# A gated graph network on one core: the state as z h - (z-1) n for every item, and another order of the ramp

## The chip, the cores and the metric

One core of a Trainium2 chip. The metric is the device time of one execution in microseconds; a profile gives the span from the first to the last instruction of one execution, which is a little shorter.

## The reference

64 graphs of 128 nodes and 128 channels, float32. x is normalised over its channels and cut at zero, then five layers of a gated graph convolution follow, with a weight of each layer's own and one GRU for all of them:

```
h = relu(layernorm(x))
for l in range(5):
    m   = h @ weight[l]                 # 128 x 128
    agg = A^T m,  A = (adj != 0)        # per graph, 128 x 128
    r = sigmoid(i_r + h_r);  z = sigmoid(i_z + h_z)     # i = agg @ w_ih.T + b_ih, h = h @ w_hh.T + b_hh
    n = tanh(i_n + r * h_n)
    h = (1 - z) * n + z * h
out = x + h * mask
```

## The kernel before

**Tiles.** Four graphs form a group, so there are 16 groups, and a tile is 128 partitions by 512 columns: channels by 4 x 128 nodes. An item is one layer of one group; there are 80. weight[l] and w_ih are multiplied into one matrix v[l] at the start. Each float32 operand of a matmul is split into two float16 parts, high and low (`hT_hl`, `agg_hl`, `v_hl`, `whh_hl`), and a product is three matmuls of 512 columns (`product`, L370 to L374).

**Order of items.** `item_order` (L28) interleaves the groups, at least four items apart: the first are (0,0) (1,0) (2,0) (3,0) (4,0) (0,1) (5,0) (1,1) (2,1) (6,0) (0,2) as (group, layer). Items are numbered k = 0 to 79 (`LAST`).

**TensorE**, step k: `from_h(k)` (nine matmuls into ps_z, ps_r and ps_hn), `aggregate(k+1)` (eight of 128 columns into ps_agg), `from_agg(k)` (nine into ps_r, ps_in, ps_z). `from_h(k)` of layer 0 waits for the transposed h0 of its group; the others for the low part of h. z has a ring of three banks; the z product of item k waits for `zdiff(k-3)`.

**ScalarE**: `agg_high`, `sigmoid_r`, `h_high`, `sigmoid_z` (in place, in the z bank), `tanh` (into n_sb, a ring of two). **VectorE**: `agg_low`, `rhn` (r times h_n, L714), `pre_n` (plus i_n, L720), `zdiff` (z d, L726), and the results, statistics and edge matrices. **GpSimd**: `difference` (d = h - n, L978), `update` (h = n + z d, L984), `h_low` (L991), `h0` (L970) and `root_of_variance` (L949). Only the last two items have z h - (z-1) n: `old_part` on GpSimd (L1049), `new_part` on VectorE (L773).

**SyncE** issues all loads, stores and the transposes by DMA: `turn_h0` (L268) for the first layer, `turn_h` (L273) for the others, each waiting for the low part that it transposes. A load of x or adj is 256 KB; `load_adj(g)` from group 6 on waits for an edge matrix six groups back.

**What sets the order.** Up to step 7 every engine's order is written out by hand: SP at L321 to L339, ScalarE at L577 to L646, VectorE at L842 to L905, GpSimd at L994 to L1039. From step 8 (`RAMP`) loops run, for VectorE:

```
agg_low(step + 1); rhn(step); pre_n(step); zdiff(step - 1)
then nat_low, v_low, result(step - 2), normalise, edge_matrix, statistics where due
```

Every engine takes its instructions in that order, and each waits for the semaphores of its operands. SP's plan from there on is sorted by due steps (L312 to L320). Twenty transposes warm TensorE up, and `keep_clock` (L455) fills with sixteen more while the first group is prepared.

Of the kernel before, what the change touches and what calls it, by code (L numbers as in the profile page):

```python
# [5 lines left out]
ALU = mybir.AluOpType  # L6
# [4 lines left out]
P = 128  # L11
# [52 lines left out]
def gnn_kernel(nc, x, adj, mask, weight_t, w_ih_t, w_hh_t, b_ih, b_hh, out):  # L64
# [23 lines left out]
    with ExitStack() as ctx:  # L88
# [30 lines left out]
        left, z_left = sb("left", [P, COLS]), ring("z_left", 2, [P, COLS])  # L119
# [4 lines left out]
        ADJ_RING, NAT0_RING, NAT_RING, STAT_RING, Z_RING = 6, 3, 4, 8, 3  # L124
# [8 lines left out]
        r_sb, t_sb, n_sb, d_sb = (ring(name, 2, [P, COLS]) for name in "rtnd")  # L133
# [8 lines left out]
        ps_z = [bank(f"ps_z{i}") for i in range(Z_RING)]  # L142
# [31 lines left out]
        diff_ready, zdiff_ready, h_ready = sem("diff_ready"), sem("zdiff_ready"), sem("h_ready")  # L174
# [32 lines left out]
        V_BANKS = [ps_in, ps_z[1], ps_z[2], ps_r, ps_z[0]]  # L207
# [23 lines left out]
        N_BANKS = [ps_x, ps_agg, ps_z[(LAST - 1) % Z_RING]]  # L231


        def out_bank(k):
            return {LAST - 2: ps_agg, LAST - 1: ps_z[(LAST - 2) % Z_RING]}.get(k, ps_x)
# [19 lines left out]
        def _(sp):  # L255
# [67 lines left out]
            sp.dma_start(whh[:, :], w_hh_t).then_inc(whh_loaded, DMA)  # L323
            load_adj(0)
            load_x(2)
            load_x(3)
            load_adj(1)
            turn_h0(0)
            load_x(4)
            load_adj(2)  # L330
            load_adj(3)
            turn_h0(1)
            load_adj(4)
            load(5)
            turn_h0(2)
            turn_h0(3)
            load_x(6)
            turn_h0(4)
            load_adj(6)  # L339
# [12 lines left out]
        def _(pe):  # L352
# [23 lines left out]
            def from_h(k):  # L376
# [11 lines left out]
                if k >= Z_RING:  # L388
                    pe.wait_ge(zdiff_ready, k - Z_RING + 1)
# [27 lines left out]
            def output(k):  # L417
                g = ORDER[k][0]
                pe.wait_ge(h_ready, k + 1)
                if k == LAST - 1:  # L420
                    pe.wait_ge(zdiff_ready, LAST - 1)
                elif k == LAST - 2:
                    pe.wait_ge(agg_lo_ready, ITEMS)
                else:
                    take_x_bank(pe, "out", k)
# [7 lines left out]
            def output_last():  # L433
# [9 lines left out]
                for i in range(2):  # L443
                    pe.wait_ge(old_ready, 2 + i)
# [4 lines left out]
                    pe.wait_ge(new_ready, 2 + i)  # L449
# [40 lines left out]
        def _(act):  # L490
# [28 lines left out]
            def sigmoid_z(k):  # L519
                z = ps_z[k % Z_RING]  # L520
                act.wait_ge(z_done, k + 1)
                to = z_left[k - LAST + 1] if k >= LAST - 1 else z
                nc.scalar.activation(to[:, :], z[:, :], ACT.Sigmoid, bias=bsum[:, 1:2],  # L523
                                     scale=unscale[:, 0:1]).then_inc(z_ready, 1)

            def tanh(k):
                act.wait_ge(pre_n_ready, k + 1)
                if k >= 2:
                    act.wait_ge(h_ready, k - 1)
                if k == LAST - 1:  # L530
                    act.wait_ge(z_ready, LAST)
                n = n_sb[k % 2] if k < LAST - 1 else N_BANKS[2]
                nc.scalar.activation(n[:, :], t_sb[k % 2][:, :], ACT.Tanh, bias=bih[:, 2:3],  # L533
# [15 lines left out]
            def last_tanh(i):  # L549
                act.wait_ge(last_pre, i + 1)  # L550
                act.wait_ge(y_ready, i + 1)
# [21 lines left out]

            def square(i, t, at, n):
# [18 lines left out]
            act.wait_ge(scale_ready, 1)  # L593
            nc.scalar.activation(whh_hl[:, HI, :], whh[:, :], ACT.Copy, scale=scale[:, 0:1]).then_inc(whh_hi_ready, 1)
            nat_high(1)
            v_copy(4)
            v_high(0)
            agg_high(0)
            act_normalise(2)
            v_high(1)  # L600
# [41 lines left out]
            agg_high(8)
# [461 lines left out]
```

## Time and profile before

| | us |
|---|---|
| median of three runs | 372.62 |
| lowest, highest | 372.42, 373.43 |
| the profiled execution's own time | 373.32 |
| its span | 371.5 |

The profile shows one execution. Busy time on TensorE is modelled, since its matmuls overlap: start times are the surer reading. PE is TensorE, PEld its weight loads, DVE is VectorE, ACT is ScalarE, POOL is GpSimd, SP is SyncE. Where a wait is named, the trace gives what ended it. A row of the timeline has the start, the duration, the engine, line and operation, the tile written and those read, and the idle time before it.

### The profile page before, as it was taken

Reading aid. Unit: us, or ns where it says so; the run is one execution under the profiler, and the core shown is the slowest. Engines: PE = TensorE matmul, PEld = TensorE weight load, DVE = VectorE, ACT = ScalarE, POOL = GpSimd, SP = SyncE. Lnnn points to the kernel's source line nnn. Section 1 sums busy time; section 2 is a strip of 40 time slices with the busy share of each in tenths; the row PEclk is TensorE's granted clock in tenths of the full one; section 3 lists DMA queues with packets and bytes.
Section 4 is the critical chain, followed back from the end, with each engine's and each line's share of the span. In section 5 each row is a group of like instructions: output and inputs, shape, how many; then the busy total and the mean of one; then the engine's idle time right before and its main releaser. Section 6 shows DMA issues by size and latency. Waiting matters only on the chain.

```text
span 371.5 us, 6544 instructions
## 1 busy us (share of the span) xinstructions
PE 362.4 (98%) x2158; PEld 187.3 (50%) x2158; DVE 301.7 (81%) x593; ACT 286.3 (77%) x442; POOL 314.3 (85%) x291
## 2 busy tenths in 40 slices
PE   7899999999999999999999999999999999999995
PEld 6544445455555545555554555555555555555553
DVE  4999888888778998989879797798775767668785
ACT  3998786888878778787887777778777777877773
POOL 3689999999899898899898898898798687877674
PEclk9999999999999999999999999999999999999999
DMA  8776835586665373764725936538083347734163
GB/s 233 156 173 142 144 60 78 98 171 106 126 62 103 76 128 63 140 117 106 140 40 117 131 66 104 68 44 155 8 132 62 60 84 100 127 59 84 31 85 114
DMA packets 163777, 37.99 MB, mean 102 GB/s; under 512 B 144928, under 2 KB 163616, under 8 KB 163744
## 3 DMA queue, kind: packets, MB, share of 16 engines
q1 hardware_dynamic: 162640, 36.79, 55.1%
q10 hardware_dynamic: 1104, 0.79, 0.7%
q8 instruction: 17, 0.28, 0.3%
q14 instruction: 16, 0.13, 0.2%
HBM read 12.40 MB, written 4.19 MB: 45 GB/s over the span
## 4 chain that ended last, share of the span: by engine, by line
PE 70%; POOL 11%; DVE 10%; issue 4%; DMA 3%; ACT 2%; DVEq 0%; SPq 0%; ACTq 0%; POOLq 0%
PE ps_r L374 7%; PE ps_r L372 7%; PE ps_r L373 7%; PE ps_z L374 7%; PE ps_z L372 7%; PE ps_z L373 7%; PE ps_hn L372 4%; PE ps_agg L366 4%; PE ps_agg L367 4%; PE ps_hn L374 4%; PE ps_hn L373 4%; PE ps_in L374 3%; PE ps_in L373 3%; PE ps_in L372 3%; POOL d L978 3%
## 5 line engine op out<-in xcount | busy, mean ns | idle before, releaser
L984 POOL TENSOR_TENSOR hT<-n,d 128x512 f32<-128x512 f32 x78 | 99.5, 1275 | 35.2 <-DVE d L726 35.1
L978 POOL TENSOR_TENSOR d<-hT,n 128x512 f32<-128x512 f32 x78 | 101.0, 1295 | 0.0
L706 DVE TENSOR_TENSOR agg_hl<-ps_agg,agg_hl 128x512 f16<-128x512 f32 x80 | 54.8, 685 | 41.1 <-ACT agg_hl L509 40.4
L533 ACT ACTIVATE n<-t,bih,unscale 128x512 f32<-128x512 f32 x78 | 63.4, 812 | 31.0 <-DVE t L720 29.6
L991 POOL TENSOR_TENSOR hT_hl<-hT,hT_hl 128x512 f16<-128x512 f32 x64 | 74.1, 1158 | 3.7 <-ACT hT_hl L559 3.4
L516 ACT ACTIVATE r<-ps_r,bsum,unscale 128x512 f32<-128x512 f32 x80 | 62.3, 779 | 5.4 <-PE ps_r L374 1.1
L714 DVE SCALAR_TENSOR_TENSOR t<-ps_hn,bhn,r 128x512 f32<-128x512 f32 x80 | 59.7, 746 | 6.5 <-ACT r L516 5.5
L523 ACT ACTIVATE ps_z<-ps_z,bsum,unscale 128x512 f32<-128x512 f32 x78 | 58.4, 749 | 6.7 <-PE ps_z L374 6.2
L509 ACT CAST agg_hl<-ps_agg 128x512 f16<-128x512 f32 x80 | 46.6, 583 | 21.8 <-PE ps_agg L367 21.5
L720 DVE TENSOR_TENSOR t<-ps_in,t 128x512 f32<-128x512 f32 x79 | 54.6, 691 | 7.8
L726 DVE TENSOR_TENSOR d<-ps_z,d 128x512 f32<-128x512 f32 x78 | 53.1, 681 | 2.7 <-POOL d L978 2.6
L559 ACT CAST hT_hl<-hT 128x512 f16<-128x512 f32 x64 | 39.0, 610 | 7.8 <-POOL hT L984 7.7
L366 PE MATMUL ps_agg<-edges,nat 128*128 128x128 f16 x320 | 44.3, 219 | 0.3 <-DMA nat<-hT_hl 0.2
L367 PE MATMUL ps_agg<-edges,nat 128*128 128x128 f16 x320 | 44.3, 219 | 0.0
L366 PEld LDWEIGHTS ps_agg<-edges,nat 128*128 128x128 f16 x320 | 31.3, 98 | 10.6 <-issue 1.0
L367 PEld LDWEIGHTS ps_agg<-edges,nat 128*128 128x128 f16 x320 | 31.3, 98 | 9.0
L372 PE MATMUL ps_z<-hT_hl,whh_hl 128*128 128x512 f16 x80 | 30.3, 379 | 1.8 <-DMA hT_hl<-nat 1.8
L372 PE MATMUL ps_hn<-hT_hl,whh_hl 128*128 128x512 f16 x80 | 30.4, 380 | 0.6 <-DVE t L714 0.5
L372 PE MATMUL ps_r<-hT_hl,whh_hl 128*128 128x512 f16 x80 | 30.3, 379 | 0.0
L373 PE MATMUL ps_z<-hT_hl,whh_hl 128*128 128x512 f16 x80 | 30.3, 379 | 0.0
L374 PE MATMUL ps_z<-hT_hl,whh_hl 128*128 128x512 f16 x80 | 30.3, 379 | 0.0
L373 PE MATMUL ps_r<-hT_hl,whh_hl 128*128 128x512 f16 x80 | 30.3, 379 | 0.0
(132 smaller groups left out, 708.4 us busy)
## 6 DMA issues: line engine op xcount, KB each, us to landing
x_in<-in_x SPq DMA_DIRECT2D x16, 256.0 KB, 3.2
adj_in<-in_adj SPq DMA_DIRECT2D x16, 256.0 KB, 3.8
x_block<-in_x SPq DMA_DIRECT2D x48, 64.0 KB, 2.4
out<-x_block SPq DMA_DIRECT2D x48, 64.0 KB, 2.0
nat<-hT_hl SPq DMA_TRANSPOSE x64, 3.3
out<-x_in SPq DMA_DIRECT2D x2, 256.0 KB, 2.3
wt<-in_weight_t ACTq DMA_DIRECT2D x1, 320.0 KB, 5.3
hT_hl<-nat SPq DMA_TRANSPOSE x16, 3.3
```

The lines of the kernel that those rows point to most:

```text
L366: nc.tensor.matmul(graph(ps_agg, b), src[:, b, :], graph(edges[g], b), start=True, stop=False)
L367: last = nc.tensor.matmul(graph(ps_agg, b), src[:, GRAPHS + b, :], graph(edges[g], b), start=False, stop=True)
L372: nc.tensor.matmul(ps[:, :], w_hi, hl[:, HI, :], start=start, stop=False)
L373: nc.tensor.matmul(ps[:, :], w_lo, hl[:, HI, :], start=False, stop=False)
L374: return nc.tensor.matmul(ps[:, :], w_hi, hl[:, LO, :], start=False, stop=stop)
L516: nc.scalar.activation(r_sb[k % 2][:, :], ps_r[:, :], ACT.Sigmoid, bias=bsum[:, 0:1], scale=unscale[:, 0:1]).then_inc(r_ready, 1)
L523: nc.scalar.activation(to[:, :], z[:, :], ACT.Sigmoid, bias=bsum[:, 1:2], scale=unscale[:, 0:1]).then_inc(z_ready, 1)
L533: nc.scalar.activation(n[:, :], t_sb[k % 2][:, :], ACT.Tanh, bias=bih[:, 2:3], scale=unscale[:, 0:1]).then_inc(n_ready, 1)
L714: nc.vector.scalar_tensor_tensor(out=t_sb[k % 2][:, :], in0=ps_hn[:, :], scalar=bhn[:, 0:1], in1=r_sb[k % 2][:, :], op0=ALU.add, op1=ALU.m ...
L978: nc.gpsimd.tensor_tensor(d_sb[k % 2][:, :], hT[g][:, :], n_sb[k % 2][:, :], ALU.subtract).then_inc(diff_ready, 1)
L984: nc.gpsimd.tensor_tensor(hT[g][:, :], n_sb[k % 2][:, :], d_sb[k % 2][:, :], ALU.add).then_inc(h_ready, 1)
L991: nc.gpsimd.tensor_tensor(hT_hl[g][:, LO, :], hT[g][:, :], hT_hl[g][:, HI, :], ALU.subtract).then_inc(h_lo_ready, 1)
```

## The change

- Every item is computed as z h - (z-1) n. `sigmoid_z` writes z to SBUF (a ring of four) instead of its bank; `old_part` on GpSimd multiplies z into h as soon as z is there; `tanh` writes n to one PSUM bank, `ps_n`; `new_part` on VectorE makes (z-1) n; `update` on GpSimd subtracts.
- The z banks go from three to two; the z product of item k waits for the sigmoid of item k-2.
- In the loop, `new_part(step - 1)` stands between `rhn(step)` and `pre_n(step)`, where `zdiff` stood behind `pre_n`.
- The hand-written orders of the ramp are new on all four engines. SP now also issues x6, adj2, x5 and adj6 ahead of the first transpose.

The diff, leading blanks cut; "..." marks what is left out.

```
-left, z_left = sb("left", [P, COLS]), ring("z_left", 2, [P, COLS])
+left = sb("left", [P, COLS])
-ADJ_RING, NAT0_RING, NAT_RING, STAT_RING, Z_RING = 6, 3, 4, 8, 3
+ADJ_RING, NAT0_RING, NAT_RING, STAT_RING, Z_RING, Z_SB = 6, 3, 4, 8, 2, 4
...
-r_sb, t_sb, n_sb, d_sb = (ring(name, 2, [P, COLS]) for name in "rtnd")
+r_sb, t_sb, d_sb = (ring(name, 2, [P, COLS]) for name in "rtd")
+z_sb = ring("z", Z_SB, [P, COLS])
...
-ps_z = [bank(f"ps_z{i}") for i in range(Z_RING)]
+ps_z, ps_n = [bank(f"ps_z{i}") for i in range(Z_RING)], bank("ps_n")
...
-diff_ready, zdiff_ready, h_ready = sem("diff_ready"), sem("zdiff_ready"), sem("h_ready")
+h_ready = sem("h_ready")
...
-V_BANKS = [ps_in, ps_z[1], ps_z[2], ps_r, ps_z[0]]
+V_BANKS = [ps_in, ps_z[1], ps_n, ps_r, ps_z[0]]
...
-N_BANKS = [ps_x, ps_agg, ps_z[(LAST - 1) % Z_RING]]
+N_BANKS = [ps_n, ps_agg]
 def out_bank(k):
-    return {LAST - 2: ps_agg, LAST - 1: ps_z[(LAST - 2) % Z_RING]}.get(k, ps_x)
+    return {LAST - 2: ps_agg, LAST - 1: ps_z[(LAST - 1) % Z_RING]}.get(k, ps_x)
...
     load_x(0)
     load_x(1)
+    load_x(3)
     load_adj(0)
     load_x(2)
-    load_x(3)
     load_adj(1)
+    load_x(6)
+    load_adj(2)
+    load_x(5)
+    load_adj(6)
     turn_h0(0)
     load_x(4)
-    load_adj(2)
+    turn_h0(1)
     load_adj(3)
-    turn_h0(1)
+    turn_h0(2)
     load_adj(4)
-    load(5)
-    turn_h0(2)
     turn_h0(3)
-    load_x(6)
+    load_adj(5)
     turn_h0(4)
-    load_adj(6)
...
         if k >= Z_RING:
-            pe.wait_ge(zdiff_ready, k - Z_RING + 1)
+            pe.wait_ge(z_ready, k - Z_RING + 1)
...
         if k == LAST - 1:
-            pe.wait_ge(zdiff_ready, LAST - 1)
+            pe.wait_ge(z_ready, LAST)
...
-            pe.wait_ge(old_ready, 2 + i)
+            pe.wait_ge(old_ready, ITEMS + i)
-            pe.wait_ge(new_ready, 2 + i)
+            pe.wait_ge(new_ready, ITEMS + i)
...
     def sigmoid_z(k):
-        to = z_left[k - LAST + 1] if k >= LAST - 1 else z
-        nc.scalar.activation(to[:, :], z[:, :], ACT.Sigmoid, bias=bsum[:, 1:2],
+        if k >= Z_SB:
+            act.wait_ge(h_ready, k - Z_SB + 1)
+        nc.scalar.activation(z_sb[k % Z_SB][:, :], z[:, :], ACT.Sigmoid, bias=bsum[:, 1:2],
     def tanh(k):
-        if k >= 2:
-            act.wait_ge(h_ready, k - 1)
-        if k == LAST - 1:
-            act.wait_ge(z_ready, LAST)
-        n = n_sb[k % 2] if k < LAST - 1 else N_BANKS[2]
-        nc.scalar.activation(n[:, :], t_sb[k % 2][:, :], ACT.Tanh, bias=bih[:, 2:3],
+        if k >= 1:
+            act.wait_ge(new_ready, k)
+        else:
+            act.wait_ge(v_raw_ready, 1)
+        nc.scalar.activation(ps_n[:, :], t_sb[k % 2][:, :], ACT.Tanh, bias=bih[:, 2:3],
...
     def last_tanh(i):
-        act.wait_ge(y_ready, i + 1)
+        if i == 0:
+            act.wait_ge(new_ready, LAST)
+        else:
+            act.wait_ge(y_ready, 2)
...
+    def whh_high():
+        act.wait_ge(scale_ready, 1)
+        nc.scalar.activation(whh_hl[:, HI, :], whh[:, :], ACT.Copy, scale=scale[:, 0:1]).then_inc(whh_hi_ready, 1)
...
     v_copy(2)
     v_copy(3)
     act_normalise(1)
-    act.wait_ge(scale_ready, 1)
-    nc.scalar.activation(whh_hl[:, HI, :], whh[:, :], ACT.Copy, scale=scale[:, 0:1]).then_inc(whh_hi_ready, 1)
+    whh_high()
     nat_high(1)
     v_copy(4)
     v_high(0)
+    v_high(1)
     agg_high(0)
     act_normalise(2)
-    v_high(1)
     nat_high(2)
     agg_high(1)
     sigmoid_r(0)
     act_normalise(3)
     nat_high(3)
-    v_high(2)
+    sigmoid_z(0)
     tanh(0)
     sigmoid_r(1)
     agg_high(2)
+    sigmoid_z(1)
     act_normalise(4)
-    sigmoid_z(0)
+    agg_high(3)
     nat_high(4)
-    agg_high(3)
     sigmoid_r(2)
+    h_high(0)
+    sigmoid_z(2)
     tanh(1)
-    sigmoid_z(1)
-    h_high(0)
+    sigmoid_r(3)
+    agg_high(4)
+    nat_high(5)
+    sigmoid_z(3)
     tanh(2)
-    sigmoid_z(2)
-    agg_high(4)
-    sigmoid_r(3)
     h_high(1)
-    nat_high(5)
     tanh(3)
+    sigmoid_r(4)
     agg_high(5)
-    sigmoid_r(4)
-    sigmoid_z(3)
-    tanh(4)
     h_high(2)
     sigmoid_z(4)
+    h_high(3)
     agg_high(6)
     sigmoid_r(5)
-    h_high(3)
+    v_high(2)
+    tanh(4)
+    nat_high(6)
     sigmoid_z(5)
     tanh(5)
-    nat_high(6)
-    agg_high(7)
     sigmoid_r(6)
     h_high(4)
+    agg_high(7)
     sigmoid_z(6)
     tanh(6)
+    sigmoid_r(7)
     agg_high(8)
-    sigmoid_r(7)
     h_high(5)
     sigmoid_z(7)
     tanh(7)
...
-    def zdiff(k):
-        dve.wait_ge(diff_ready, k + 1)
+    def new_part(k):
         dve.wait_ge(z_ready, k + 1)
-        nc.vector.tensor_tensor(d_sb[k % 2][:, :], ps_z[k % Z_RING][:, :], d_sb[k % 2][:, :],
-                                ALU.mult).then_inc(zdiff_ready, 1)
+        dve.wait_ge(n_ready, k + 1)
+        if k >= 2:
+            dve.wait_ge(h_ready, k - 1)
+        nc.vector.scalar_tensor_tensor(out=d_sb[k % 2][:, :], in0=z_sb[k % Z_SB][:, :], scalar=1.0,
+                                       in1=ps_n[:, :], op0=ALU.subtract, op1=ALU.mult).then_inc(new_ready, 1)
...
-    def new_next_to_last():
-        dve.wait_ge(n_ready, LAST)
-        new_part(LAST - 1, N_BANKS[2], slice(0, COLS))
     def last_new(i):
+        h = HALVES[i]
+        dve.wait_ge(z_ready, ITEMS)
-        new_part(LAST, N_BANKS[i], HALVES[i])
+        dve.wait_ge(h_ready, LAST - 1)
+        nc.vector.scalar_tensor_tensor(out=d_sb[LAST % 2][:, h], in0=z_sb[LAST % Z_SB][:, h], scalar=1.0,
+                                       in1=N_BANKS[i][:, h], op0=ALU.subtract, op1=ALU.mult).then_inc(new_ready, 1)
...
     nat_low(0)
     statistics(2)
-    weight_unscale()
-    edge_matrix(1)
+    statistics(3)
     whh_low()
     nat_low(1)
-    statistics(3)
+    v_low(0)
+    edge_matrix(1)
     agg_low(0)
-    v_low(0)
     edge_matrix(2)
+    weight_unscale()
     v_low(1)
     nat_low(2)
     statistics(4)
     rhn(0)
     agg_low(1)
+    edge_matrix(3)
     pre_n(0)
     nat_low(3)
     statistics(5)
     rhn(1)
     agg_low(2)
-    edge_matrix(3)
+    new_part(0)
+    pre_n(1)
+    statistics(6)
+    nat_low(4)
+    rhn(2)
     edge_matrix(4)
-    pre_n(1)
-    zdiff(0)
-    nat_low(4)
     agg_low(3)
-    rhn(2)
     pre_n(2)
+    new_part(1)
     normalise(5)
-    zdiff(1)
-    statistics(6)
     rhn(3)
     agg_low(4)
     pre_n(3)
+    new_part(2)
     edge_matrix(5)
-    zdiff(2)
     nat_low(5)
+    new_part(3)
+    rhn(4)
     agg_low(5)
-    rhn(4)
     pre_n(4)
+    normalise(6)
+    edge_matrix(6)
+    rhn(5)
+    agg_low(6)
+    new_part(4)
+    pre_n(5)
     statistics(7)
-    zdiff(3)
-    agg_low(6)
-    rhn(5)
-    pre_n(5)
-    normalise(6)
-    zdiff(4)
+    rhn(6)
     agg_low(7)
-    rhn(6)
+    new_part(5)
+    pre_n(6)
     nat_low(6)
-    pre_n(6)
-    zdiff(5)
-    edge_matrix(6)
-    agg_low(8)
+    new_part(6)
     rhn(7)
     pre_n(7)
-    zdiff(6)
+    agg_low(8)
     for step in range(RAMP, ITEMS):
         if step + 1 < ITEMS:
             agg_low(step + 1)
         if step == LAST:
-            new_next_to_last()
+            new_part(LAST - 1)
...
         if step == LAST - 1:
-            zdiff(step - 1)
+            new_part(step - 1)
         if step < LAST:
             rhn(step)
+        if step < LAST - 1:
+            new_part(step - 1)
+        if step < LAST:
             pre_n(step)
         if step == LAST - 1:
             result_masked()
-        if step < LAST - 1:
-            zdiff(step - 1)
...
-    def difference(k):
+    def old_part(k, c=slice(0, COLS)):
-        pool.wait_ge(n_ready, k + 1)
+        pool.wait_ge(z_ready, k + 1)
-        nc.gpsimd.tensor_tensor(d_sb[k % 2][:, :], hT[g][:, :], n_sb[k % 2][:, :],
-                                ALU.subtract).then_inc(diff_ready, 1)
+        nc.gpsimd.tensor_tensor(hT[g][:, c], z_sb[k % Z_SB][:, c], hT[g][:, c], ALU.mult).then_inc(old_ready, 1)
     def update(k):
-        g = ORDER[k][0]
-        pool.wait_ge(zdiff_ready, k + 1)
-        nc.gpsimd.tensor_tensor(hT[g][:, :], n_sb[k % 2][:, :], d_sb[k % 2][:, :],
-                                ALU.add).then_inc(h_ready, 1)
+        h = hT[ORDER[k][0]]
+        pool.wait_ge(old_ready, k + 1)
+        pool.wait_ge(new_ready, k + 1)
+        nc.gpsimd.tensor_tensor(h[:, :], h[:, :], d_sb[k % 2][:, :], ALU.subtract).then_inc(h_ready, 1)
...
     root_of_variance(2)
+    h0(0)
     root_of_variance(3)
-    h0(0)
     h0(1)
     root_of_variance(4)
+    old_part(0)
     h0(2)
-    difference(0)
     root_of_variance(5)
+    old_part(1)
+    update(0)
+    root_of_variance(6)
+    h_low(0)
+    old_part(2)
     h0(3)
-    update(0)
-    difference(1)
-    h_low(0)
-    difference(2)
     update(1)
-    root_of_variance(6)
+    old_part(3)
+    update(2)
     h_low(1)
-    h0(4)
-    update(2)
-    difference(3)
-    difference(4)
     update(3)
     h_low(2)
+    h_low(3)
+    h0(4)
+    old_part(4)
+    update(4)
     h0(5)
-    difference(5)
-    update(4)
-    h_low(3)
+    old_part(5)
+    old_part(6)
+    update(5)
     h_low(4)
-    update(5)
-    difference(6)
     h_low(5)
+    old_part(7)
     update(6)
-    difference(7)
+    root_of_variance(7)
     h_low(6)
-    root_of_variance(7)
...
     for step in range(RAMP, ITEMS):
+        update(step - 1)
         if step < LAST:
-            update(step - 1)
-        if step < LAST - 1:
-            difference(step)
-        if step == LAST - 1:
-            old_part(LAST - 1, slice(0, COLS))
-        if step == LAST:
-            sum_next_to_last()
+            old_part(step)
+        else:
             old_part(LAST, HALVES[0])
             old_part(LAST, HALVES[1])
```

## Rows read from the trace of the kernel before

**Rows 1.** The page, busy us, share of the span and instructions of TensorE.
```profile
PE 362.4 (98%) x2158; PEld 187.3 (50%) x2158; DVE 301.7 (81%) x593; ACT 286.3 (77%) x442; POOL 314.3 (85%) x291
```

**Rows 2.** Windows view: stretch, its us, busy by engine, clock, DMA share, GB/s.
```profile
core 0: us, PE busy (x) PEld busy (x) DVE busy (x) ACT busy (x) POOL busy (x), PEclk, DMA share, GB/s
206.00:356.00 150.00, 150.00 (x898) 76.36 (x897) 114.95 (x189) 115.86 (x169) 124.05 (x104) 1.00 0.51 82
```

**Rows 3.** Timeline, TensorE: start us, us; products waiting, first matmuls of some aggregates.
```profile
13.98 0.38 PE L372 MATMUL ps_z<-hT_hl,whh_hl 128*128 128x512 f16 x1 [1.31 <-DMA hT_hl<-nat]
...
16.18 0.22 PE L366 MATMUL ps_agg<-edges,nat 128*128 128x128 f16 x1
...
19.27 0.39 PE L372 MATMUL ps_z<-hT_hl,whh_hl 128*128 128x512 f16 x1 [0.46 <-DMA hT_hl<-nat]
...
52.46 0.22 PE L366 MATMUL ps_agg<-edges,nat 128*128 128x128 f16 x1
...
65.45 0.22 PE L366 MATMUL ps_agg<-edges,nat 128*128 128x128 f16 x1
...
70.14 0.22 PE L366 MATMUL ps_agg<-edges,nat 128*128 128x128 f16 x1
...
135.11 0.22 PE L366 MATMUL ps_agg<-edges,nat 128*128 128x128 f16 x1
...
139.94 0.22 PE L366 MATMUL ps_agg<-edges,nat 128*128 128x128 f16 x1
...
200.58 0.22 PE L366 MATMUL ps_agg<-edges,nat 128*128 128x128 f16 x1
...
205.14 0.22 PE L366 MATMUL ps_agg<-edges,nat 128*128 128x128 f16 x1
...
356.75 0.22 PE L366 MATMUL ps_agg<-edges,nat 128*128 128x128 f16 x1
```

**Rows 4.** Groups by line and form, GpSimd and VectorE: busy us, mean ns.
```profile
L978 POOL TENSOR_TENSOR d<-hT,n 128x512 f32<-128x512 f32 x78 | 101.0, 1295 | 0.0
L1049 POOL TENSOR_TENSOR hT<-z_left,hT 128x512 f32<-128x512 f32 x1 | 1.3, 1277 | 0.0
L726 DVE TENSOR_TENSOR d<-ps_z,d 128x512 f32<-128x512 f32 x78 | 53.1, 681 | 2.7 <-POOL d L978 2.6
L773 DVE SCALAR_TENSOR_TENSOR d<-z_left,ps_z 128x512 f32<-128x512 f32 x1 | 0.7, 687 | 0.3 <-ACT ps_z L533 0.3
```

**Rows 5.** Timeline, 138 to 143 us: rhn, TensorE, pre_n, tanh, agg_high, sigmoid_r, rhn.
```profile
138.48 0.74 DVE L714 SCALAR_TENSOR_TENSOR t<-ps_hn,bhn,r 128x512 f32<-128x512 f32 x1
...
139.28 0.39 PE L372 MATMUL ps_hn<-hT_hl,whh_hl 128*128 128x512 f16 x1 [0.32 <-DVE t L714]
...
139.32 0.69 DVE L720 TENSOR_TENSOR t<-ps_in,t 128x512 f32<-128x512 f32 x1
...
140.05 0.81 ACT L533 ACTIVATE n<-t,bih,unscale 128x512 f32<-128x512 f32 x1 [1.60 <-DVE t L720]
...
140.77 0.56 ACT L509 CAST agg_hl<-ps_agg 128x512 f16<-128x512 f32 x1
...
141.24 0.78 ACT L516 ACTIVATE r<-ps_r,bsum,unscale 128x512 f32<-128x512 f32 x1
...
142.05 0.75 DVE L714 SCALAR_TENSOR_TENSOR t<-ps_hn,bhn,r 128x512 f32<-128x512 f32 x1
```

**Rows 6.** Timeline, VectorE: the zdiff that waited longest for GpSimd.
```profile
65.57 0.69 DVE L726 TENSOR_TENSOR d<-ps_z,d 128x512 f32<-128x512 f32 x1 [0.69 <-POOL d L978]
```

**Rows 7.** Head: windows as in rows 2; landing time of transposes 1, 2; filler matmuls.
```profile
5.00:9.90 4.90, 4.43 (x16) 2.90 (x16) 4.33 (x24) 2.25 (x8) 2.86 (x7) 1.00 1.11 291
9.90:11.60 1.70, 1.70 (x18) 1.42 (x17) 1.63 (x8) 1.50 (x4) 0.62 (x1) 1.00 0.03 8
...
hT_hl<-nat SPq DMA_TRANSPOSE x1, 3.2
...
hT_hl<-nat SPq DMA_TRANSPOSE x1, 4.9
...
11.41 1.26 PE L459 MATMUL ps_hn<-ident 128*128 128x128 f32 x10
```

More of the change, by code:

```diff
@@ L767, in last_pre_n @@
                                         ALU.add).then_inc(last_pre, 1)
-            def new_part(k, n, h):
-                dve.wait_ge(z_ready, k + 1)
-                dve.wait_ge(h_ready, k - 1)
-                nc.vector.scalar_tensor_tensor(out=d_sb[k % 2][:, h], in0=z_left[k - LAST + 1][:, h], scalar=1.0,
-                                               in1=n[:, h], op0=ALU.subtract, op1=ALU.mult).then_inc(new_ready, 1)
             def result_masked():
@@ L1044, in add_left @@
                                         ALU.add).then_inc(left_ready, 1)
-            def old_part(k, c):
-                h = hT[ORDER[k][0]]
-                pool.wait_ge(z_ready, k + 1)
-                nc.gpsimd.tensor_tensor(h[:, c], z_left[k - LAST + 1][:, c], h[:, c], ALU.mult).then_inc(old_ready, 1)
-            def sum_next_to_last():
-                h = hT[ORDER[LAST - 1][0]]
-                pool.wait_ge(old_ready, 1)
-                pool.wait_ge(new_ready, 1)
-                nc.gpsimd.tensor_tensor(h[:, :], h[:, :], d_sb[(LAST - 1) % 2][:, :], ALU.subtract).then_inc(h_ready, 1)
             for step in range(RAMP, ITEMS):
+                update(step - 1)
                 if step < LAST:
-                    update(step - 1)
-                if step < LAST - 1:
-                    difference(step)
-                if step == LAST - 1:
-                    old_part(LAST - 1, slice(0, COLS))
-                if step == LAST:
-                    sum_next_to_last()
+                    old_part(step)
+                else:
                     old_part(LAST, HALVES[0])
```

## The prediction

> **What bounds the kernel now.** I read the page's busy shares first: TensorE is busy 98% of the span [rows 1]. A share is a mean, so next the windows view of the long middle: from 206 to 356 us TensorE is busy 150.00 of 150.00 us at a granted clock of 1.00, while VectorE, ScalarE and GpSimd have 115, 116 and 124 us of work [rows 2]. The third view is the timeline of TensorE, cut to the first matmul of some aggregates. There is one aggregate a step, so their distance is the length of a step. From aggregate 44 (205.14) to aggregate 79 (356.75) it is 151.61 / 35 = 4.332 us [rows 3]. That is TensorE's own work: eighteen 512-column matmuls and eight of 128 columns.
>
> So only TensorE's idle time can move the end. From aggregate 1 (16.18) to aggregate 79 (356.75) there are 78 steps in 340.57 us, and 78 x 4.332 = 337.9: all waits between make 2.7 us. The same rows say where: 1.63 us up to aggregate 9 (36.28 for eight steps, 34.65 without a wait), 0.36 between 12 and 13 (4.69), 0.50 between 28 and 29 (4.83), 0.23 between 43 and 44 (4.56). What is left of the span is the head (the first recurrent product starts at 13.98, when the transposed h0 of group 0 lands) and the tail of 14.8 us after aggregate 79.
>
> **The change, part by part.**
>
> Per item, GpSimd. The difference (1295 ns) becomes the product z h; the last two items of this kernel already have it, and the 128x512 one took 1277 ns [rows 4]. The update only turns from an addition to a subtraction of the same shape. 78 x 18 ns is 1.4 us of busy time, beside a busy TensorE: 0 on the path.
>
> Per item, VectorE. zdiff (681 ns) becomes (z-1) n. The same instruction on item 78 took 687 ns [rows 4]: 78 x 6 ns, hidden: 0. What moves is its place: between rhn and pre_n instead of behind pre_n. Behind it wait pre_n, then tanh, and since ScalarE works in order, the next agg_high and sigmoid_r. One backlogged round is in [rows 5]: rhn 138.48, pre_n 139.32 (0.84 later, it waits for rhn), tanh 140.05 (0.73), agg_high 140.77 (0.72), sigmoid_r 141.24 (0.47), the next rhn 142.05 (0.81): 3.57 us. In the new order rhn to new_part is a start distance that the trace doesn't show; I take rhn's 0.74 less the 0.08 by which neighbours overlap, 0.67, and then 0.61 to pre_n. The round is 0.44 longer, 4.01 us, under the 4.332 of TensorE. Bounds: 3.57 (nothing added) and 4.26 (a whole 0.69 added). Each is under a step, so it never paces; but after a heavy VectorE step the lag now shrinks by 0.3 us per step, not 0.76.
>
> Against that, pre_n no longer stands idle for rhn. A step in which VectorE is the bound is 0.84 + 0.61 - 0.67 - 0.61 = 0.17 us shorter. TensorE stops when rhn begins less than 0.80 us ahead of its next ps_hn product (138.48 to 139.28 [rows 5]). The waits at 29 and 44 each end a run of two or three such steps, so 0.3 to 0.5 us comes off: 29 keeps 0.1 to 0.2, 44 goes. **Terms: -0.3 and -0.2.** Bounds: 0 and -0.73.
>
> The wait at 13 starts elsewhere: zdiff stood at 65.57, idle 0.69, for GpSimd's late difference [rows 6], and edges and agg_low stood behind it. new_part waits for z, n and the update two items back, none of which GpSimd's lag of one item touches. **Term: -0.35** (bounds 0 and -0.36).
>
> z banks 2 instead of 3. The z product of item k now waits for the sigmoid of item k-2, which can run from the end of step k-2; the product comes a whole step (4.33 us) later, and the sigmoid starts within 1 us: 0. tanh writes one bank: tanh(k) waits for new_part(k-1), which stands ahead of pre_n(k) anyway: 0. ScalarE's sigmoid now writes SBUF and its tanh PSUM, the reverse of before; whatever that changes by tens of ns lies in its idle time (116 of 150 us busy [rows 2]): 0; if that cover were gone, 78 x 0.03 is 2.3 us.
>
> The tail. Step 78 keeps its order, step 79 too; only waits change names, for events long past. 0, between -0.1 and +0.1.
>
> **The head is the costly part.** SP now issues x6, adj2, x5 and adj6 ahead of turn_h0(0): four more loads of 256 KB, 1.05 MB. From 5 to 9.9 us the transfers ran at 291 GB/s, and from 9.9 to 11.6 at 8 GB/s: the queue was empty when the transpose was issued at 10.74, and it landed 3.2 us later [rows 7]. 1.05 MB at 291 GB/s is 3.6 us, so the loads now end near 13.5. adj6 waits for edges(0) and is the last of them. The transpose's packets, which began about 11.65, then begin at 13.5: +1.85, landing at 15.8. The second transpose of before is the row that shows the size: with one x and two adj loads just ahead, it took 4.9 us instead of 3.2 [rows 7]; 10.74 + 4.9 = 15.65. Bounds: 13.98 (loads and transpose pass each other) and 17.3 (a delay of 3.4 us, twice that of the second transpose). I take 15.75, between the sum and the row that is nearest.
>
> Then by hand, in program order of each engine: aggregate 1 needs from_h(0) (1.95 us), so 17.7 (+1.6). The second transpose now has one load ahead and not three; it lands near 18.2 and is not awaited, where before it held the product at 19.27 [rows 3]: aggregate 2 at 22.1 (+0.9), 3 at 26.5 (+0.8). Aggregate 5 needs item 0's h turned. With 0.6 to 0.8 us for an instruction of VectorE or ScalarE and 1.25 for one of GpSimd [rows 4, 5]: z(0)'s products end at 17.7 + 0.44 + 1.95 + 0.16 = 20.3; ScalarE has agg_high(1) from 18.4, sigmoid_r(0), four normalising pieces (1.6 us) and nat_high(3) ahead of sigmoid_z(0), which ends at 22.6; tanh(0) ends at 23.4, sigmoid_r(1) at 24.2; VectorE follows with rhn(1), agg_low(2) and new_part(0), until 26.2; GpSimd has old_part(1) until 27.5, update(0) until 28.8, the variance root of group 6 until 30.0, h_low(0) until 31.1. The transpose lands 3.2 us later, at 34.4, before the 35.2 at which TensorE comes (22.1 + 3 x 4.33 + 0.1). Small waits come up in the new order instead (edges(4) now stands ahead of agg_low(3) for aggregate 4, rhn(4) behind new_part(3), agg_low(8) behind pre_n(7)): 0.1 to 0.3 us each, 0.45 together. Sum of the ramp up to aggregate 9: +1.6 (first product) - 1.63 (the old waits) + 0.45 (new ones) = **+0.4**. Bounds: -1.6 and +2.
>
> **Sum:** +0.4 - 0.35 - 0.3 - 0.2 = -0.45 us. The profiled execution took 373.32 us with a span of 371.5; it lies 0.7 above the median of 372.62. Its sum gives 372.87; carried over to the median, 372.2.
>
> **The rivals.** A measurement of this kernel can tell about 0.3%, 1.1 us, from no change: below 371.5 is faster, above 373.7 slower.
>
> (a) The head costs nothing and the ramp's waits go. For it: the loads and the transpose may share the engines, and even with the transpose in time VectorE's order holds aggregate 2 at 21.1. Then aggregate 9 comes 1 to 1.6 us early, and with the three waits gone (0.85 to 1.1) the sum is -2.1: 370.5. Against it: the 4.9 us of the second transpose. Chance 0.33, with those cases in which the hand sum is 0.7 too high.
>
> (b) Slower: GpSimd's order late in the ramp. h_low(0) stands behind the root of group 6, which waits for statistics(6) on VectorE, behind pre_n(1), new_part(0), tanh(0) and, on ScalarE, the normalising of group 3. My sum leaves this chain 0.75 us of slack. From the point at which item 0's transpose lands after 35.2, each us goes straight to TensorE at aggregate 5. Late by 2.2 more, it gives 372.2 + 2.2 = 374.4. Against it: each link was placed with durations of before and the slack isn't small. Chance 0.12.
>
> (c) Slower: the clock. TensorE now idles from 12.7 (the end of its filler transposes, [rows 7]) to about 15.75, 3.1 us; before it was 1.3 us, with the clock at 1.00. If the clock falls from 2.4 to 1.2 GHz in that gap, each of the next products takes twice its 0.217 us spacing; half a step to a whole one at that rate costs 2 to 4 us, of which the ramp swallows part: 374.5. Chance 0.08.
>
> The Trainium skill ("TensorE: Matmul & The Clock Gate", part 1) says that the clock is gated by recent activity and returns to its lower level after TensorE has idled. By that rule a longer gap is the dangerous one; the one gap that this trace has did not trigger it, and the longer one isn't in it.
>
> (d) The new formula does not shorten anything in the steady part: that is in my forecast already, since TensorE paces it.
>
> **How the numbers follow.** Forecast (no change to tell, with the ramp within 1 us of my sum) 0.47; (a) 0.33; (b) and (c) 0.20 together. The likeliest gives 372.2. The range goes from (a)'s 370.3 to just short of (b) and (c), 374.0. Faster 0.33, same 0.47, slower 0.20.
>
> **What would show it.** In the new profile: the first recurrent product at 15.5 to 16 instead of 13.98, with the DMA as its releaser; the second not waiting; aggregate 9 near 52.9; a step of 4.33 us from there on, no 4.69 at 13, at most 4.5 at 29, 4.33 at 44; 14.8 us after aggregate 79. VectorE's idle time for GpSimd gone, GpSimd's update starting 0.8 us earlier in a step and changing nothing. I am wrong if the first product starts at 14 or after 17, if the granted clock dips at 13 to 20 us, if a step in the middle is above 4.33 repeatedly (then the longer round paces), or if aggregate 5 waits for its transpose.

## The result and the profile after

The changed kernel took 374.9 us (median of 7 runs, 373.21 to 375.5), the kernel before 372.77 in the runs beside it: the ratio is 1.005 with an interval of 1.0037 to 1.0063. It is slower by 2.1 us, on the other side of the forecast 372.2 and outside its range.

The seven runs are not one cloud. Here are their times with the mean granted clock of the span:

```
374.90 (0.995)  375.23 (0.995)  373.64 (1.000)  375.50 (0.995)  375.22 (0.995)  374.86 (0.995)  373.21 (1.000)
```

Five at a lower clock have a median of 375.2, two at the full clock 373.4; these two lie inside the range of the prediction, the five outside. So there are two costs: 0.6 us that every run pays, and 1.8 us that five of seven paid. The profiled execution (374.90 us, span 373.1) is one of the five. The windows view of its head, with the columns of [rows 2]:

```profile
core 0: us, PE busy (x) PEld busy (x) DVE busy (x) ACT busy (x) POOL busy (x), PEclk, DMA share, GB/s
11.50:15.06 3.56, 0.66 (x7) 0.42 (x4) 3.49 (x18) 3.56 (x9) 1.76 (x4) 1.00 1.21 283
15.06:16.30 1.24, 1.24 (x6) 0.51 (x7) 1.24 (x3) 1.24 (x4) 1.15 (x1) 0.88 1.35 156
16.30:19.40 3.10, 3.10 (x15) 1.70 (x14) 2.76 (x14) 0.94 (x3) 2.83 (x6) 0.50 0.59 144
19.40:23.00 3.60, 3.60 (x18) 1.59 (x17) 2.12 (x4) 3.18 (x8) 1.49 (x4) 1.00 0.57 130
```

The loads ran on at 283 GB/s behind the issue of the transpose, where before they had ended ahead of it ([rows 7]: 8 GB/s). TensorE had 0.66 us of work in 3.56, and the clock was granted at half, 1.2 instead of 2.4 GHz, from about 16.0 to 19.4. The clock fell when TensorE had been back at work for nearly 1 us; that it is the gap ahead that counts is what e2, e5 and e10 below show. The timeline of TensorE in the same stretch, with its filler transposes, the first product and the aggregates that answer to [rows 3]:

```profile
10.45 0.22 PE L368 MATMUL ps_agg<-edges,nat 128*128 128x128 f16 x1
...
10.90 1.26 PE L461 MATMUL ps_hn<-ident 128*128 128x128 f32 x10
15.06 0.39 PE L374 MATMUL ps_z<-hT_hl,whh_hl 128*128 128x512 f16 x1 [2.91 <-DMA hT_hl<-nat]
...
15.94 0.56 PE L375 MATMUL ps_r<-hT_hl,whh_hl 128*128 128x512 f16 x1
...
18.00 0.31 PE L368 MATMUL ps_agg<-edges,nat 128*128 128x128 f16 x1
...
23.02 0.22 PE L368 MATMUL ps_agg<-edges,nat 128*128 128x128 f16 x1
...
54.19 0.22 PE L368 MATMUL ps_agg<-edges,nat 128*128 128x128 f16 x1 [0.37 <-DVE agg_hl L714]
...
358.47 0.22 PE L368 MATMUL ps_agg<-edges,nat 128*128 128x128 f16 x1
```

The first product waited 2.91 us for the transposed h0. Aggregate 9 came at 54.19 (52.46 before), aggregate 79 at 358.47 (356.75): the whole loss lies ahead of aggregate 9, and the 70 steps behind it took 304.28 us (358.47 less 54.19) against 304.29 (356.75 less 52.46). The transpose itself, in the view of DMA issues with the time to landing, where [rows 7] have 3.2 us:

```profile
hT_hl<-nat SPq DMA_TRANSPOSE x1, 4.7
```

### The profile page after: what moved, and what is told of

Same layout as the page of the kernel before. It is cut to its first block, busy times and chain, and to the rows that moved or that the text cites. A ratio compares the mean times of both kernels' runs of the same rounds, so it can differ in the third digit from the quotient of the medians.

```text
span 373.1 us, 6701 instructions
## 1 busy us (share of the span) xinstructions
PE 363.3 (97%) x2158; PEld 187.9 (50%) x2158; DVE 297.9 (80%) x593; ACT 283.6 (76%) x442; POOL 314.3 (84%) x291
## 4 chain that ended last, share of the span: by engine, by line
PE 73%; DVE 7%; issue 3%; ACT 3%; DVEq 0%; ACTq 0%
PE ps_r L376 7%; PE ps_r L375 7%; PE ps_r L374 7%; PE ps_z L375 7%; PE ps_z L374 7%; PE ps_z L376 7%; PE ps_agg L368 4%; PE ps_agg L369 4%; PE ps_hn L374 4%; PE ps_hn L376 4%; PE ps_hn L375 4%; PE ps_in L374 4%; PE ps_in L376 4%; PE ps_in L375 4%; DVE t L728 2%
## 5 line engine op out<-in xcount | busy, mean ns | idle before, releaser
L990 POOL TENSOR_TENSOR hT<-hT,d 128x512 f32<-128x512 f32 x79 | 100.8, 1276 | 14.7 <-DVE d L737 14.1
L984 POOL TENSOR_TENSOR hT<-z,hT 128x512 f32<-128x512 f32 (+1 forms) x81 | 103.6, 1280 | 2.8 <-ACT z L526 2.7
L535 ACT ACTIVATE ps_n<-t,bih,unscale 128x512 f32<-128x512 f32 x79 | 61.8, 782 | 53.3 <-DVE t L728 53.0
L526 ACT ACTIVATE z<-ps_z,bsum,unscale 128x512 f32<-128x512 f32 x80 | 62.2, 778 | 7.2 <-PE ps_z L376 6.7
L737 DVE SCALAR_TENSOR_TENSOR d<-z,ps_n 128x512 f32<-128x512 f32 x79 | 53.5, 678 | 0.9 <-issue 0.9
L374 PE MATMUL ps_z<-hT_hl,whh_hl 128*128 128x512 f16 x80 | 30.3, 379 | 2.9 <-DMA hT_hl<-nat 2.9
L374 PE MATMUL ps_hn<-hT_hl,whh_hl 128*128 128x512 f16 x80 | 30.6, 383 | 0.5 <-DVE t L722 0.3
L376 PE MATMUL ps_r<-hT_hl,whh_hl 128*128 128x512 f16 x80 | 30.6, 382 | 0.0
L375 PE MATMUL ps_hn<-hT_hl,whh_hl 128*128 128x512 f16 x80 | 30.6, 382 | 0.0
L376 PE MATMUL ps_hn<-hT_hl,whh_hl 128*128 128x512 f16 x80 | 30.6, 382 | 0.0
L374 PE MATMUL ps_r<-agg_hl,v_hl 128*128 128x512 f16 x80 | 30.6, 382 | 0.0
```

What stands on the lines that cost most here:

```text
L374: nc.tensor.matmul(ps[:, :], w_hi, hl[:, HI, :], start=start, stop=False)
L375: nc.tensor.matmul(ps[:, :], w_lo, hl[:, HI, :], start=False, stop=False)
L376: return nc.tensor.matmul(ps[:, :], w_hi, hl[:, LO, :], start=False, stop=stop)
L526: nc.scalar.activation(z_sb[k % Z_SB][:, :], z[:, :], ACT.Sigmoid, bias=bsum[:, 1:2], scale=unscale[:, 0:1]).then_inc(z_ready, 1)
L535: nc.scalar.activation(ps_n[:, :], t_sb[k % 2][:, :], ACT.Tanh, bias=bih[:, 2:3], scale=unscale[:, 0:1]).then_inc(n_ready, 1)
L984: nc.gpsimd.tensor_tensor(hT[g][:, c], z_sb[k % Z_SB][:, c], hT[g][:, c], ALU.mult).then_inc(old_ready, 1)
```

## The experiments

Times are medians. A run counts as low when its mean clock was below 0.9965. The kernel before was run beside each batch: 372.81 (e1 to e4), 373.15 (e5 to e8), 373.0 (e9 to e11) and 372.45 us (e12); its mean clock never fell below 0.998.

**The loads.** Five kernels changed SP's list or what TensorE does in the gap.

e1: SP's list of the kernel before in the changed kernel.

```
-x3 ... x6, adj2, x5, adj6, turn_h0(0), x4, turn_h0(1), adj3 ...
+... adj1, turn_h0(0), x4, adj2, adj3, turn_h0(1), adj4, x5, adj5, turn_h0(2), turn_h0(3), x6, turn_h0(4), adj6
```

> The changed kernel with SP's list of the kernel before (first transpose ahead of x6, adj2, x5 and adj6). Theory (the four loads delay the first transpose, TensorE idles 2.9 us and its clock falls): first product near 13.7 us instead of 15.1, granted clock 1.000 in every run, 372.2 us (371.5 to 373.0). Rival (the new formula, the two z banks or the new order on the engines cost the 2 us): 374 us or more, whatever the first product does.

The first product came at 13.84 and no run of 12 was low, as the theory has it (it waited 1.46 us, and no longer for the transpose but for `whh_low`, which stands behind statistics(3) in the new order). But the time was 373.49 (ratio 1.0008, 0.9991 to 1.0025), 1.3 us above what I expected. The new VectorE order takes statistics(6) ahead of rhn(2), and with the old list x6 isn't there:

```profile
27.07 0.87 DVE L688 BATCH_NORM_STATS2 stats<-x_in 128x6 f32<-128x128 f32 x4 [1.67 <-DMA x_in<-in_x]
...
29.64 0.39 PE L374 MATMUL ps_hn<-hT_hl,whh_hl 128*128 128x512 f16 x1 [0.92 <-DVE t L722]
30.66 0.22 PE L368 MATMUL ps_agg<-edges,nat 128*128 128x128 f16 x1 [0.20 <-DVE agg_hl L714]
```

VectorE stood 1.67 us for the load, and TensorE lost 1.5 behind it (aggregate 3 at 24.87, 4 at 30.66: 5.79 us instead of 4.33). The early x6 had a purpose; e4 shows that it needn't stand ahead of the first transpose for it.

e2: a filler in the gap.

```
-            keep_clock(10)
+            keep_clock(34)
```

> The changed kernel with 34 filler transposes instead of 10 behind aggregate 0, 0.107 us each, so that TensorE is busy until about 14.8. Theory: the first product stays at 15.1, granted clock 1.000 in every run, 373.3 us, as in the two runs of seven in which the clock did not fall: the clock alone is worth 1.7 us, the delay alone 0.6. Rival (the low clock costs nothing because the ramp waits for other engines anyway): 374.9 us as now.

373.49 us (ratio 1.0019, 1.0005 to 1.0034), no run of 12 low (one of them took 375.12 at 0.999, as some of the kernel before also do). The product came as late as before, but TensorE had been busy up to it:

```profile
15.24 0.39 PE L374 MATMUL ps_z<-hT_hl,whh_hl 128*128 128x512 f16 x1 [0.24 <-DMA hT_hl<-nat]
...
52.73 0.22 PE L368 MATMUL ps_agg<-edges,nat 128*128 128x128 f16 x1 [0.37 <-DVE agg_hl L714]
```

This separates the two costs. From aggregate 0 (10.67) to aggregate 9 it took 42.06 us; the changed kernel with the low clock took 43.74, the kernel before 41.50. The clock is 1.7 us, the late product with all new waits 0.6. What the late product costs by itself is not split from those waits.

e3: only SP's list of the changed kernel, in the kernel before.

> The kernel before with only SP's list of the changed one. Theory: first product at 15.1, clock below 1.000 in most runs, 1.5 to 2.5 us slower than before: 374.3 to 375.3 us. Rival (the loads cost nothing, the rest of the change does): 372.8 us.

373.94 us, and the twelve runs fell into two halves: six low at 374.6, six at 372.9. The loads alone bring the low clock and its 1.7 us. The delay of the first product alone cost the old order next to nothing (372.9 against 372.8), since the wait for the second transpose, which held it before, is gone with the same list. The profiled execution was one at the full clock, and not what I expected of the gap: its fillers began at 13.40 instead of 11.41, so TensorE waited only

```profile
15.50 0.39 PE L373 MATMUL ps_z<-hT_hl,whh_hl 128*128 128x512 f16 x1 [0.84 <-DMA hT_hl<-nat]
```

What the gap was in its low runs isn't known.

e4: the loads spread.

```
+... adj0, x2, adj1, adj2, turn_h0(0), x4, turn_h0(1), x5, adj3, turn_h0(2), x6, adj4, turn_h0(3), adj5, turn_h0(4), adj6
```

> The changed kernel with adj2 alone ahead of the first transpose and x5, x6, adj6 spread behind the others. Theory: first product near 13.9, clock 1.000, 371.8 us (371.0 to 372.5), at or a little under the kernel with SP's old list, since the second transpose and x6 come earlier. Rival (the new order costs): 374 us or more.

372.49 us, ratio 0.9985 (0.9968 to 1.0001), no run low. With the list put right, the change is 0.3 us under the kernel before and not to be told from it. That this is near the 372.2 of the forecast is luck: the forecast was for a late first product and 0.85 us off the middle, and e4 has the first product on time (41.05 us from aggregate 0 to 9, 41.50 before) and only 0.1 off the middle (304.21 us to aggregate 79, 304.29 before).

e9: three early loads instead of four (adj6 behind the transpose).

> The changed kernel with three of the four early loads (x6, adj2, x5) still ahead of the first transpose and adj6 behind it. Theory (the transpose queues behind the bytes ahead of it, 0.9 us a load): first product near 14.2 instead of 15.1, idle gap 2.0 us, clock 1.000, 372.7 us. Rival (the transpose is held by adj6's late issue, not by the bytes): 13.8 as with one load.

The transpose landed after 3.8 us, the product started at 14.35, 372.86 us with two runs of ten low at 374.1 (the eight others 372.8).

```profile
hT_hl<-nat SPq DMA_TRANSPOSE x1, 3.8
...
14.35 0.39 PE L374 MATMUL ps_z<-hT_hl,whh_hl 128*128 128x512 f16 x1 [1.98 <-DMA hT_hl<-nat]
```

So three early loads still hold the transpose, and the rival's 13.8 did not come: the bytes ahead count, not adj6's late issue alone. But the loads are not worth the same. With none or one of them ahead (before, e1, e4, e12) the transpose took 3.2 us, with three 3.8, with four 4.7: the first three together cost 0.6, since the queue had stood empty ahead of the transpose ([rows 7]) and took part of them in that time, and only the fourth costs its full 0.9 (0.7 of the first product).

**The gap and the clock.** e5 took the ten filler transposes out of the changed kernel, e10 out of the kernel before.

```
-            keep_clock(10)
```

> The changed kernel without the ten filler transposes behind aggregate 0: TensorE idles 4.2 us ahead of the first product, not 2.9. Theory (the idle gap brings the clock down): it falls in every run, 375.1 us or up to 1 us more if it stays low longer; no run near 373.4. Rival (the fall has another cause, such as the transfers): five to seven low runs of ten as now.

> The kernel before without its ten filler transposes: TensorE idles 2.6 us ahead of the first product and not 1.3; no transfer is touched. Theory (idle time alone brings the clock down, in a share of the runs that grows with the gap: none at 1.3, half or more at 2.9, all at 4.2 us): low in some of ten runs, 1.7 us more in those, 372.8 in the others. Rival (it needs the transfers): 372.8 in all.

e5: 375.22 us, six runs of six low, two of them at 0.991 and 376.2 and 376.6 us. e10: 373.33 us; the clock fell in five runs of eleven without any transfer touched, so idle time is enough. But its low runs took 373.33 and the others 373.26: here the fall cost nothing that can be told. The part of my theory that it always costs 1.7 us fell. The old order loses 1.6 us to waits right behind ([rows 3]), which the slower products can fill; that this is why is argued, not shown, for the profiled execution of e10 was not a low one. It fits e3, where the old order has only 0.4 us of waits between aggregates 1 and 9 and a low run costs 1.7. The gap of e5 and that of e10:

```profile
15.03 0.39 PE L374 MATMUL ps_z<-hT_hl,whh_hl 128*128 128x512 f16 x1 [4.00 <-DMA hT_hl<-nat]
...
14.01 0.38 PE L372 MATMUL ps_z<-hT_hl,whh_hl 128*128 128x512 f16 x1 [2.37 <-DMA hT_hl<-nat]
```

All kernels, by the wait ahead of the first product in the trace of each:

| kernel | wait ahead of the first product | low runs |
|---|---|---|
| e2 | 0.24 us | 0 of 12 |
| before | 1.31 | 0 of 88 (four batches) |
| e1, e4, e7, e8, e11, e12 | 1.40 to 1.57 | 0 of 56 |
| e9 | 1.98 | 2 of 10 |
| e10 | 2.37 | 5 of 11 |
| changed | 2.91 | 5 of 7 |
| e5 | 4.00 | 6 of 6 |
| e3 | 0.84 (a run at the full clock) | 6 of 12 |
| e6 | 1.29, and 2.35 at 26.20 | 3 of 5 |

The profiled gap of each kernel stands for runs of slightly different gaps. The last two rows stand outside the order: e3's profiled gap is not that of its low runs, and in e6 TensorE waited again, 2.35, 1.03 and 1.61 us, behind its first product. Where its clock fell is not shown. The rule of the Trainium skill ("TensorE: Matmul & The Clock Gate", part 1) that the clock returns to its lower level after idling is borne out by e2, e5 and e10, as a matter of chance that grows with the gap in the first seven rows.

**The formula.** e6: the new formula, banks and loop, with the old hand-written orders and the old list.

```
-            zdiff(k) / difference(k)        (at their old places)
+            new_part(k) / old_part(k)
```

> The new formula, the banks and the loop of the changed kernel with the hand-written ramp orders and SP's list of the kernel before (zdiff replaced by new_part and difference by old_part at their places). Theory: clock 1.000; the waits at 13, 29 and 44 shrink by 0.9 us together, a new one of 0.5 near 21 comes up; 372.5 us (371.8 to 373.3), no change to tell from the kernel before. Rival (the formula gains by itself): 371.5 or less. Rival (the formula costs): 373.8 or more.

382.54 us, ratio 1.0238; three of its five runs were low (382.6), the two others took 381.3. So the clock is 1.3 us of the miss, which was my largest. The waits of TensorE in that kernel:

```profile
PE ps_z L374 <- ACT z L526: 5.3, 4, 2.3
...
PE ps_r L374 <- ACT r L518: 1.6, 2, 1.3
```

With two z banks the z product waits for the sigmoid two items back, and in the old order that sigmoid stands behind a tanh, which now waits for new_part of the item ahead. The new ramp order puts each sigmoid_z ahead of tanh. So the two banks, with the one bank for n, are free only together with the new order, and the old ramp can't be kept.

e7: n in two SBUF tiles and new_part behind pre_n in the loop, with e4's list. Unused tiles of v_raw made room.

```
-                nc.scalar.activation(ps_n[:, :], ...
+                nc.scalar.activation(n_sb[k % 2][:, :], ...
-                                               in1=ps_n[:, :], ...
+                                               in1=n_sb[k % 2][:, :], ...
```

> The changed kernel with the loads spread (as in e4), n in two SBUF tiles instead of one PSUM bank, and new_part behind pre_n in the loop, where zdiff stood. new_part then reads two SBUF tiles. If the order of the loop made the new waits at 18 and 21, they go and this gives 371.7 us. If reading two SBUF tiles beside a working GpSimd is what costs, new_part grows from 0.68 to above 1 us or GpSimd's instructions from 1.27 to above 1.4, waits come up over the whole length, and it is 374 us or more.

380.27 us, ratio 1.0192. new_part and h_low in that kernel, by line and form, and new_part with n in PSUM (e4) in the block below:

```profile
L735 DVE SCALAR_TENSOR_TENSOR d<-z,n 128x512 f32<-128x512 f32 x79 | 80.7, 1021 | 1.0 <-issue 0.9
...
L994 POOL TENSOR_TENSOR hT_hl<-hT,hT_hl 128x512 f16<-128x512 f32 x64 | 86.0, 1344 | 0.5
```

```profile
L737 DVE SCALAR_TENSOR_TENSOR d<-z,ps_n 128x512 f32<-128x512 f32 x79 | 53.5, 677 | 0.9 <-issue 0.9
...
L996 POOL TENSOR_TENSOR hT_hl<-hT,hT_hl 128x512 f16<-128x512 f32 x64 | 74.3, 1162 | 25.4 <-ACT hT_hl L564 25.1
```

Two inputs in SBUF make new_part 1021 ns instead of 677, and GpSimd's h_low 1344 instead of 1162: each holds the other up. The Trainium skill ("SBUF — State Buffer", Who interferes with whom) says that a VectorE instruction with two SBUF inputs contends with a GpSimd instruction that reads SBUF; this run agrees. That n lies in PSUM is, by these durations, what keeps the formula from costing; e7 also changed the place of new_part, and how the 7.8 us over e4 divide between the two isn't shown.

**The middle.** e8: e4 with two moves.

```
-            pre_n(7)
             agg_low(8)
+            pre_n(7)
-        LATE_V = {2: 8, 3: 13, 4: 18}
+        LATE_V = {2: 8, 3: 13, 4: 16}
```

> e4 with agg_low(8) ahead of pre_n(7), and v_low(4) in step 16 instead of 18, where statistics follow it. Theory (the 0.53 us at aggregate 9 is agg_low(8) queued behind a pre_n that waits for rhn; the 0.49 at aggregate 21 is v_low(4), held by GpSimd to 1.49 us in a full step): both go, 371.5 us (371.2 to 371.9), against 372.5 of e4. Rival (VectorE is just full there): 372.5, the waits reappear a step later.

371.85 us, ratio 0.9964 (0.9951 to 0.9977): the fastest kernel of the study, 1.3 us under the one before. The 0.53 us at aggregate 9 went. First the order in e4, then in e8:

```profile
49.41 0.75 DVE L722 SCALAR_TENSOR_TENSOR t<-ps_hn,bhn,r 128x512 f32<-128x512 f32 x1
50.27 0.69 DVE L728 TENSOR_TENSOR t<-ps_in,t 128x512 f32<-128x512 f32 x1
...
50.88 0.68 DVE L714 TENSOR_TENSOR agg_hl<-ps_agg,agg_hl 128x512 f16<-128x512 f32 x1
```

```profile
49.57 0.75 DVE L722 SCALAR_TENSOR_TENSOR t<-ps_hn,bhn,r 128x512 f32<-128x512 f32 x1
50.24 0.68 DVE L714 TENSOR_TENSOR agg_hl<-ps_agg,agg_hl 128x512 f16<-128x512 f32 x1
50.84 0.68 DVE L728 TENSOR_TENSOR t<-ps_in,t 128x512 f32<-128x512 f32 x1
```

pre_n right behind its own rhn starts 0.86 us later; with agg_low between, that starts after 0.67, and pre_n 0.60 behind it. The second move took the wait at 21 away and left v_low(4) itself at 1.52 us; it now falls in a step with room, though the wait at aggregate 18 grew by 0.15 and one of 0.16 came up at 13. The wait at 21 in the changed kernel, with aggregate 20 for a mark of the step, against the same place before (lines 805 and 984 there):

```profile
102.13 0.22 PE L368 MATMUL ps_agg<-edges,nat 128*128 128x128 f16 x1
102.14 1.27 POOL L990 TENSOR_TENSOR hT<-hT,d 128x512 f32<-128x512 f32 x1
...
102.33 1.49 DVE L809 SCALAR_TENSOR_TENSOR v_hl<-v_raw,scale,v_hl 128x384 f16<-128x384 f32 x1
...
106.31 0.39 PE L374 MATMUL ps_hn<-hT_hl,whh_hl 128*128 128x512 f16 x1 [0.33 <-DVE t L722]
```

```profile
100.29 0.61 DVE L805 SCALAR_TENSOR_TENSOR v_hl<-v_raw,scale,v_hl 128x384 f16<-128x384 f32 x1
...
100.46 1.57 POOL L984 TENSOR_TENSOR hT<-n,d 128x512 f32<-128x512 f32 x1 [0.52 <-DVE d L726]
100.46 0.22 PE L366 MATMUL ps_agg<-edges,nat 128*128 128x128 f16 x1
```

v_low reads two SBUF tiles. Before, it began 0.17 us ahead of GpSimd's update, took 0.61 us, and the update was held to 1.57. Since the change it begins 0.19 behind the update, which takes its 1.27, and VectorE is the one held, 1.49. The update begins with the aggregate in both; it is v_low that moved back. It followed zdiff, for which update waits, directly; now pre_n stands between new_part and v_low. VectorE also came 0.7 us later into that step (agg_low 1.99 us behind aggregate 19, before 1.26). Which of the two makes the wait of 0.5 isn't shown, for e8 changed both.

The 0.3 us at aggregate 18 have another cause, read from the trace alone:

```profile
87.67 0.62 ACT L564 CAST hT_hl<-hT 128x512 f16<-128x512 f32 x1 [1.09 <-POOL hT L990]
...
89.49 0.69 DVE L708 SCALAR_TENSOR_TENSOR nat<-ps_x,nat 128x512 f16<-128x512 f32 x1 [0.93 <-ACT nat L507]
```

GpSimd's update ends late there, ScalarE's h_high waits for it with nat_high behind, and VectorE's nat_low waits for nat_high with the edges, agg_low and rhn of the step behind. Before, nat_low had no wait at this place.

e11: e8 with statistics(3) behind agg_low(0).

> e8 with statistics(3) behind agg_low(0) instead of ahead of whh_low. Theory (in e8 the first product waits 1.5 us for whh_low and aggregate 1 for agg_low(0), both queued behind statistics(3)): first product near 13.4, aggregate 1 near 15.5 and not 16.3, 371.2 us (370.8 to 371.7). Rival (VectorE's later work of the ramp holds TensorE anyway): 371.8.

372.6 us, 0.7 more than e8. The first product came at 13.79 and aggregate 1 at 16.14 (e8: 13.96 and 16.33), hardly earlier, for the first product now waited 1.40 us for the transpose; and statistics(3) now delays rhn(0), for which TensorE waited 0.78 us at 20.76. The rival was right, and more.

e12: e4's list in the kernel before.

> The kernel before with SP's list of e4 (adj2 ahead of the first transpose, x4 alone ahead of the second). Theory (the second transpose is no longer awaited, but the old order's later waits remain): aggregate 2 at 20.7 instead of 21.2, 372.3 us (371.9 to 372.9); then e4's and e8's times owe to the new orders what they are under it. Rival (the loads alone give all that e8 has): 371.9 or less.

372.72 us beside 372.45 (ratio 1.0008, 0.9999 to 1.0017): no gain. The old order gives the earlier second transpose back at aggregates 5, 7 and 8. So e8's 1.3 us are those of new order, e8's two moves and new list together.

## Why the prediction was wrong

**The step that failed is rival (c), the clock, and its weight.** The mechanism, its place and its price stood in the prediction: a gap of about 3.1 us instead of 1.3, a fall to 1.2 GHz, 374.5 us. I gave it 0.08, because the one gap in the trace had kept the clock. The sum itself has no term for it: its +0.4 for the head takes the late product at the full clock. It came in five of seven runs and cost 1.7 to 1.8 us; e2, e5 and e10 show that the gap brings it, and e3 that the loads do. A row that shows no harm at 1.3 us bounds nothing at 3. The price itself, 374.5 us, was near the 374.9 measured.

**The head.** The size of the delay held: the transpose landed after 4.7 us (forecast near 5), the product 4.61 us behind aggregate 0 instead of 3.02, +1.6. At the full clock (e2) the ramp up to aggregate 9 cost 0.56 us more than before (42.06 against 41.50), against +0.4 in the sum.

**The middle was mis-sized.** The three waits shrank about as forecast: at 13 none, at 29 0.16 (137.29 to 141.78), at 44 0.03 (202.43 to 206.79).

```profile
67.18 0.22 PE L368 MATMUL ps_agg<-edges,nat 128*128 128x128 f16 x1
...
71.51 0.22 PE L368 MATMUL ps_agg<-edges,nat 128*128 128x128 f16 x1
```

But 0.3 came up at 18 and 0.5 at 21, so the terms of -0.85 measured as -0.01. I had counted one direction only: what ends VectorE's idle time. The prediction had no term for what VectorE's new order does to the places of its other instructions: v_low now falls behind GpSimd's update instead of ahead of it. (The update does start earlier in most steps, against its aggregate by 0.5 us in the median and not by 0.8, but not in that of v_low(4).) The lag shrinks by about 0.3 us a step now, as computed (rhn from 92.02 to 95.99 is 3.97 us, forecast 4.01).

**The parts add up.** 372.2 forecast, 0.84 for the middle and 0.16 for the ramp make 373.2; the two runs at the full clock took 373.4. With the low clock's 1.7 the parts make 374.9, the median of the seven. Without the fall, the time would have been inside the range, but still on the other side of no change from the forecast.

**The two z banks at 0** held for the new order, and only there: with the old one, e6 has 5.3 us of waits for them. My argument looked at the distance of the products and not at what stands ahead of the sigmoid on ScalarE.

**At 0 and right:** the per-item instructions (678 ns for new_part; old_part took 1294, as the difference had, and not the 1277 of the one row; it stayed hidden), the tail (14.6 us behind aggregate 79, 14.8 before) and the steady step of 4.33 us.

## What to carry to other kernels

Before moving loads ahead of a transpose or any DMA that the first matmuls wait for, count the bytes in the queue when it is issued: about 0.9 us per 256 KB here once the queue has no idle time left to take them, 0.6 for the first three together. A filler of dummy transposes has to reach near the first real product (waits of 0.24 us and, but for e6, of 1.3 to 1.6 us left no run low); if a change makes the gap longer, the filler has to grow with it, or the low clock is a matter of chance and the median of a few runs as well. And a gap, a free buffer or a shared way to SBUF that a trace shows harmless is so only in that order of work: when the order changes, price it again for the new order.

## What was not expected of the hardware

The clock did not fall in the gap but after TensorE had gone back to work: about 1.0 us after in the changed kernel and in e5, 0.5 in e9; the low stretch lasted 3.4 us in the changed kernel. Gaps of 1.98 to 2.91 us brought it down in some executions of a kernel and not in others. And what it costs depends on the kernel: 1.8 us in the changed one, 1.7 in e3, 1.3 in e9, and nothing in e10, where five runs at 0.995 took 373.33 us and six at the full clock 373.26.
